# A time-mixing layer with routed experts: grouped expert numbers, a reordered routing head with one-hots on half-precision pairs, and the bias product's pick on the weights' side

## The chip, the cores and the metric

The kernel runs on one core of a Trainium2 chip. Its time is the device time of one execution in microseconds (us). A core has five engines with a queue of their own each: PE (TensorE, matrix products and transposes into PSUM), DVE (VectorE), ACT (ScalarE), POOL (GpSimd) and SP (SyncE, which here only issues DMAs). They meet at semaphores: an instruction raises one when it is done, and another queue waits for a count. Each queue runs in order, so everything behind a waiting instruction waits as well.

## What is computed

The input x is 2 x 2048 tokens of 128 values. With xn the layer norm of x, the result is x + s * silu(f).

- s, the time mixing: xm = xn * time_mix + (xn of the token before) * (1 - time_mix); k = exp(min(xm Wk, 60)), v = xm Wv, r = xm Wr. Along time, wkv is a decayed sum of k*v and sum_k one of k (decay exp(-exp(time_decay)) per channel, the token itself weighted by exp(time_first)); s = (sigmoid(r) * wkv / sum_k) Wo.
- f, eight experts with the best one taken: e = argmax(xn Wg + bg) of the token; h = relu(xn W1[e] + b1[e]) with 512 values; f = h W2[e] + b2[e].

All of it is float32.

## The kernel before, in words

**Layer norm and gate.** The 4096 tokens are 32 tiles of 128 (NT = 32), in two halves of 16 (one for each of the two sequences), and 8 column blocks of 512. DVE takes the statistics (L462), ACT the square root (`deviation`, L697), DVE finishes rstd and nbias, and POOL, ACT and DVE normalise tiles between them (L401, L708, L496). PE transposes a block of four tiles (`transposes(k)`, L870), ACT copies it to `xnT` (L715) and multiplies by time_mix (`mix_here`, L721), DVE adds the shifted part (`mix_shifted`, L509). PE forms the gate's logits (`logits`, L879), ACT copies them (L727), PE transposes them back to tokens (`logits_by_token`, L888). SP stores the normalised rows to `xn_rows` in device memory, behind the loads of W1 and W2.

**Routing head, mostly on DVE.** For each half, `pick_experts` (L538 to L546) finds the best expert of each token as a one-hot `oh` and its running counts `cum`. PE's `ranks` (L898 to L904) turns them into the rank of each token within its expert. `place_rows` (L555 to L560) splits the rank into a tile number and a row within the tile. Tokens of one expert fill tiles of 128 places of their own: 39 tiles ("slots") are enough for every distribution (SLOTS = 39, NS = 40 with padding). `rows_onehot` (L566) compares each token's row with 0 to 127, 16 tiles at a time; L590 and L592 compare its slot with 0 to 39 and multiply by the token's number. A product of the two one-hots over the 32 tiles on PE (L956) gives, for every place, which token belongs there. From it DVE makes `gidx`, the indices to gather (L604, L605), `etab`, the expert of each slot (L607 to L610), and `sidx`, the indices to scatter to (L611 to L617).

**Projections.** `kvr(m)` is one f32 product of 512 columns, 24 in all (k, v and r of each sequence, four blocks each). PE runs INV_AFTER = 12 of them, then the inverse product, then up to EARLY = 13, and the others one per slot in the expert loop. ACT copies each (`copy_kvr`). `cap_keys` (L599) is the min with 60 over one sequence on DVE; `exp_k` and `scale_k` follow on ACT. `attend(q)` is DVE's scan and division for block q, eight of them, about 9 us each.

**Expert loop.** For slot s, POOL gathers 128 rows of `xn_rows` with an indirect DMA (L425) eight slots ahead, and scatters the rows of slot s-2 to `g_rows` (L432): 78 indirect DMAs, in the order gather, scatter, gather, scatter. PE transposes the gathered rows (L962), forms h^T in four products with the weights `w1e` (L970), and in `layer2` adds the bias product (L978) and four products with W2 (L983). ACT copies the transposed rows (L776), applies relu with the bias b1 (L784) and copies the result to `gout` (L793). SP copies the slot's W1 from `w1` to `w1e` in SBUF (L316). PE, ACT and SP each read the slot's expert from `etab` into a register, one value per slot (`value_load`). After the last scatter, SP loads `g_rows` back, ACT applies silu, DVE multiplies by s and adds x, and SP stores.

**b2's bias.** b2 is split on POOL into three bf16 parts that sum to the f32 value (L406 to L413). The parts are multiplied with the one-hot `same_row` into `pick2`, which has 8 x 128 columns (L416). The bias product has a matrix of ones as its stationary operand and, as its moving one, the 128 columns of `pick2` at the expert.

The functions that the diff touches:

## Time and profile before

| | |
|---|---|
| median of 3 runs | 178.77 us (177.44 to 179.81) |
| the profiled execution | 178.4 us, its span 176.6 us |
| PE / weight loads / DVE / ACT / POOL busy | 139.9 / 108.9 / 120.6 / 110.8 / 116.8 us |
| first and last gather issued | 44.62 / 143.06 us |
| last scatter issued | 157.12 us |

A row of the trace has the start in us, the time in us, the engine, the line of the kernel, the operation, output <- inputs, the shape, and how many merged. In brackets stand the engine's idle time just before it and what ended that. Where merged rows overlap, the time is from the first start to the last end.

### The profile page before, as it was taken

The page shows a single profiled execution, that of the slowest core. Times are in us where ns is not written, and L with a number is a line of the kernel's source. Part 1 is how long each engine was busy: PE and PEld are TensorE (multiplying, and loading weights), DVE is VectorE, ACT ScalarE, POOL GpSimd, SP SyncE. Part 2 cuts the span into 40 slices and gives each one's busy share as a digit, 9 for nine tenths or more (in the row PEclk, how much of TensorE's full clock was granted, in tenths as well). Part 3 has the DMA queues.
Part 4 walks back from the last instruction along what each step waited for, and adds up shares of the span by engine and source line. Part 5 has one row for each costly group of instructions (what it writes and reads, how often), then busy time and mean ns, then how long its engine had stood idle before and what let it go on. Part 6 is the DMA issues. An engine that isn't in the chain of part 4 may idle for free.

```text
span 176.6 us, 3662 instructions
## 1 busy us (share of the span) xinstructions
PE 139.9 (79%) x960; PEld 108.9 (62%) x960; DVE 120.6 (68%) x217; ACT 110.8 (63%) x330; POOL 116.8 (66%) x162
## 2 busy tenths in 40 slices
PE   7996878898489999999999999999989799400000
PEld 2443444344158787878989999998989789300000
DVE  1497788999999999999997999996000000000893
ACT  2426994775648868669897767676747466601540
POOL 6879799200787777887787878787777777760000
PEclk9999999999858999999999999999999999975555
DMA  3963999900234343334244445454544553115996
GB/s 97 286 163 81 370 311 304 341 30 0 88 117 137 114 158 129 129 106 163 94 164 153 168 142 179 143 181 135 168 168 139 150 161 126 46 59 172 291 293 195
DMA packets 28419, 28.49 MB, mean 161 GB/s; under 512 B 3096, under 2 KB 20112, under 8 KB 28400
## 3 DMA queue, kind: packets, MB, share of 16 engines
q1 hardware_dynamic: 25328, 23.14, 40.9%
q0 software_dynamic: 2496, 5.12, 10.1%
q8 instruction: 9, 0.15, 0.3%
q10 hardware_dynamic: 576, 0.01, 0.2%
q14 instruction: 10, 0.08, 0.2%
HBM read 11.27 MB, written 6.75 MB: 102 GB/s over the span
## 4 chain that ended last, share of the span: by engine, by line
PE 31%; POOL 25%; DMA 13%; DVE 13%; issue 9%; ACT 3%; ACTq 1%; SPq 1%; POOLq 1%; DVEq 0%
POOL g_rows L432 13%; PE ps L970 10%; POOL xg L425 8%; PE ps L983 8%; DMA xg<-xn_rows,gidx 6%; PE ps L917 6%; DMA wg<-in_L_ffn_Wg 3%; DMA kT<-g_rows 3%; PE ps L879 2%; DVE kT L675 2%; PE ps L962 2%; DVE kT L680 2%; PE ps L994 2%; POOL ser L390 1%; DMA g_rows<-gout,sidx 1%
## 5 line engine op out<-in xcount | busy, mean ns | idle before, releaser
L425 POOL DMA_INDIRECT xg<-xn_rows,gidx x39 | 45.7, 1171 | 24.1 <-DVE gidx L605 12.6
L784 ACT ACTIVATE ohhi_hidif<-ps,b1T 128x128 f32<-128x128 f32 x156 | 44.9, 377 | 20.8 <-PE ps L970 20.3
L432 POOL DMA_INDIRECT g_rows<-gout,sidx x39 | 44.3, 1137 | 11.9 <-issue 8.5
L983 PE MATMUL ps<-w,ohhi_hidif 128*128 x312 | 43.3, 282 | 0.4 <-ACT ohhi_hidif L784 0.4
L970 PE MATMUL ps<-xgT,w1e 128*128 128x128 f32 x312 | 42.7, 281 | 0.2 <-ACT xgT L776 0.2
L983 PEld LDWEIGHTS ps<-w,ohhi_hidif 128*128 128x128 f32 x312 | 38.0, 192 | 4.5 <-issue 4.1
L970 PEld LDWEIGHTS ps<-xgT,w1e 128*128 128x128 f32 x312 | 39.2, 197 | 1.1 <-issue 0.6
L675 DVE TENSOR_TENSOR kT<-kT,xn_sb 128x512 f32<-128x512 f32 x8 | 5.5, 688 | 41.5 <-ACT kT L848 41.4
L917 PE MATMUL ps<-xmT,wT 128*128 128x512 f32 x48 | 24.6, 629 | 3.1 <-DVE xmT L509 3.1
L776 ACT COPY xgT<-ps 128x128 f32<-128x128 f32 x39 | 11.5, 296 | 6.8 <-PE ps L962 6.8
L962 PE MATMUL ps<-ident,xg 128*128 128x128 f32 x39 | 11.5, 295 | 3.5 <-DMA xg<-xn_rows,gidx 3.5
L646 DVE RECIPROCAL ohlo<-ohlo 128x256 f32<-128x256 f32 x8 | 14.0, 1744 | 0.0
L651 DVE RECIPROCAL ohlo<-ohlo 128x256 f32<-128x256 f32 x8 | 13.9, 1738 | 0.0
L858 PE MATMUL ps<-ones 128*128 128x512 bf16 x46 | 12.7, 444 | 1.0 <-POOL ones L337 1.0
L917 PEld LDWEIGHTS ps<-xmT,wT 128*128 128x128 f32 x48 | 8.3, 196 | 8.1 <-issue 7.8
L793 ACT COPY gout<-ps 128x128 f32<-128x128 f32 x39 | 11.5, 294 | 1.8 <-PE ps L983 1.2
L848 ACT ACTIVATE kT<-kT 128x512 f32<-128x512 f32 x8 | 5.0, 630 | 10.8 <-DMA kT<-g_rows 10.7
L462 DVE BATCH_NORM_STATS2 stats<-x_sb 128x6 f32<-128x128 f32 x32 | 7.3, 279 | 5.7 <-DMA x_sb<-in_L_attn_x 5.7
L634 DVE TENSOR_TENSOR_SCAN z<-a,z,kT 128x512 f32<-128x512 f32 x8 | 10.2, 1278 | 0.0
L637 DVE TENSOR_TENSOR_SCAN z<-a,z,vT 128x512 f32<-128x512 f32 x8 | 10.1, 1259 | 0.0
L858 PEld LDWEIGHTS ps<-ones 128*128 128x128 bf16 x46 | 5.0, 111 | 8.1 <-issue 3.3
L962 PEld LDWEIGHTS ps<-ident,xg 128*128 128x128 f32 x39 | 5.7, 147 | 6.6 <-DMA xg<-xn_rows,gidx 5.8
(150 smaller groups left out, 207.7 us busy)
## 6 DMA issues: line engine op xcount, KB each, us to landing
w1e<-w SPq DMA_DIRECT2D x39, 256.0 KB
x_sb<-in_L_attn_x SPq DMA_DIRECT2D x8, 256.0 KB, 5.9
w<-in_L_ffn_W SPq DMA_DIRECT2D x1, 2048.0 KB, 9.4
xn_rows<-xn_sb SPq DMA_DIRECT2D x2, 1024.0 KB, 13.0
kT<-g_rows SPq DMA_DIRECT2D x8, 256.0 KB, 5.2
out_x<-kT SPq DMA_DIRECT2D x8, 256.0 KB, 2.8
xg<-xn_rows,gidx POOLq DMA_INDIRECT x39, 3.0
g_rows<-gout,sidx POOLq DMA_INDIRECT x39, 2.5
```

The lines of the kernel that those rows point to most:

```text
L425: g.indirect_dma_start(xg[j][:, :], None, xn_rows, bass.IndirectOffsetOnAxis(gidx[:, s:s + 1], 0)).then_inc(gathered[j], 16)
L432: g.indirect_dma_start(g_rows, bass.IndirectOffsetOnAxis(sidx[:, s:s + 1], 0), gout[j][:, :], None).then_inc(scattered[j], 16)
L646: v.reciprocal(rden[:, half_a], den[:, half_a]).then_inc(dve_step, 1)
L651: v.reciprocal(rden[:, half_b], den[:, half_b]).then_inc(dve_step, 1)
L776: s.copy(xgT[n % 2][:, :], psXg[n % 2][:, 0:P]).then_inc(layer1_in, 1)
L784: last = s.activation(hidT[n % 2][:, cols], psH[n % 2][:, cols], ACT.Relu, bias=b1T[:, bass.ds(e * HC + c, 1)])
L793: s.copy(gout[n % RING][:, :], psYe[n % 2][:, 0:P]).then_inc(g_ready, 1)
L858: t.matmul(psS[:, :], ones[:, :], ones[:, 0:1].to_broadcast([P, BLK]), start=True, stop=True)
L917: last = t.matmul(bank_of(m)[:, :], wT[:, w, :], xmT[:, c * BLK:(c + 1) * BLK], start=True, stop=True)
L962: t.transpose(psXg[n % 2][:, 0:P], xg[n % RING][:, :], ident[:, :]).then_inc(xgT_ps, 1)
L970: last = t.matmul(psH[n % 2][:, cols], w1e[n % 2][:, cols], xgT[n % 2][:, :], start=True, stop=True)
L983: last = t.matmul(psYe[n % 2][:, 0:P], hidT[n % 2][:, cols], w2[:, bass.ds(e * HC + c, 1), :].rearrange("p o d -> p (o d)"), start=False, ...
```

## The change

1. **Grouped expert numbers.** A class `Experts` loads eight values of `etab` into eight registers at once, on PE, ACT and SP, where each slot had a load of its own.
2. **Routing head.** `deviation(1)` comes one copy earlier on ACT. `split_bias` (b2's three parts) moves from POOL to DVE, ahead of `pick_experts(0)`. On PE, transposes(7) goes ahead of ranks(0), and logits(7) ahead of the weight transposes; ACT copies the logits ahead of the weights. The mixing of block 3 comes ahead of `pick_experts(1)` and that of block 4 behind it. `lo_h`, `hi_h` and the token numbers are held twice in pairs of f16, and the one-hots are written over pairs, all operands f16. The second half of `ohlo` is made in two parts, and the inverse product waits for each part apart. It runs after 8 projections instead of 12, and EARLY is 12 instead of 13. `cap_keys(0)` moves from ahead of DVE's wait for the product to behind `gidx` and `etab`; two of the four `exp_k` of sequence 0 move into the expert loop.
3. **Bias.** b1 is loaded once; only b2 is split. ACT makes `sel`, for each expert a 96 x 128 bf16 matrix with ones in the expert's rows. It is the stationary operand of the bias product, and the split b2 the moving one. `same_row`, `pick2` and their POOL instructions go.

```diff
-INV_AFTER = 3 * NBB
-EARLY = 3 * NBB + 1
+INV_AFTER = 2 * NBB
+EARLY = 3 * NBB
+class Experts:
+    def __init__(self, eng, name, etab):
+        self.eng, self.name, self.etab, self.of = eng, name, etab, []
+    def fetch(self):
+        n = len(self.of)
+        regs = [self.eng.alloc_register(f"{self.name}_{n + i}") for i in range(GROUP)]
+        self.eng.load(regs, self.etab[0:1, n:n + GROUP])
+        self.of += [self.eng.snap(r, donate=True, min_val=0, max_val=E - 1) for r in regs]
+    def fetch_for(self, n):
+        if n % GROUP == 0 and n < NS:
+            self.fetch()
...
+            experts = Experts(sp, "sp_expert", etab)
             for n in range(SLOTS):
-                e = sp.value_load(etab[0:1, n:n + 1], min_val=0, max_val=E - 1)
+                experts.fetch_for(n)
...
-            step.link(g.memset(same_row[:, :], 0.0))
-            for m in range(0, P, BQ):
-                ins = g.affine_select(out=same_row[:, :], ...)
...
-            step.link(g.tensor_copy(bias_part[:, 0, :, :], bias_nat[:, :, :]))
...
-            g.tensor_tensor(pick2[:, :, :], bias_rows[:, 1, :].unsqueeze(1).to_broadcast([BK, E, P]),
-                            same_row[0:BK, 0:E].unsqueeze(2).to_broadcast([BK, E, P]), ALU.mult
-                            ).then_inc(bias_ready, 1)
...
-                return v.tensor_tensor(ohlo[:, t, :], iota_q[:, :].unsqueeze(1).to_broadcast([P, HN, P]),
-                                       lo_h[:, t].unsqueeze(2).to_broadcast([P, HN, P]), ALU.is_equal)
+            pairs = lambda a: a.rearrange("p (j two) -> p j two", two=2).unsqueeze(1)
+            grid_of = lambda a: a.rearrange("p n (j two) -> p n j two", two=2)
+            def rows_onehot(n0, n1):
+                shape = [P, n1 - n0, P // 2, 2]
+                return v.tensor_tensor(grid_of(ohlo[:, n0:n1, :]), pairs(iota_q[:, :]).to_broadcast(shape),
+                                       lo_h[:, n0:n1, :].unsqueeze(2).to_broadcast(shape), ALU.is_equal)
+            def split_bias():
+                dve.wait_ge(ld_bias, 16 * 4)
+                step.link(v.tensor_copy(b2_part[:, 0, :], b2_nat[:, :]))
+                step.link(v.tensor_tensor(b2_rest[:, 0, :], b2_nat[:, :], b2_part[:, 0, :], ALU.subtract))
...
+                for j in range(3):
+                    rows = slice(j * BQ, (j + 1) * BQ)
+                    last = v.tensor_copy(b2_rows[rows, :], b2_part[rows, j, :])
+                last.then_inc(bias_ready, 1)
             dve.wait_ge(omt_ready, 1)
             mix_shifted(0)
             mix_shifted(1)
+            split_bias()
             pick_experts(0)
             mix_shifted(2)
             place_rows(0)
-            rows_onehot(0)
+            rows_onehot(0, HN)
+            mix_shifted(3)
             pick_experts(1)
-            mix_shifted(3)
+            mix_shifted(4)
             place_rows(1)
...
-            step.link(v.tensor_tensor(is_hi[:, :, :], iota_s[:, :].unsqueeze(1).to_broadcast([P, NT, NS]),
-                                      hi_h[:, :].unsqueeze(2).to_broadcast([P, NT, NS]), ALU.is_equal))
-            v.tensor_tensor(ohhi[:, :, :], is_hi[:, :, :], tokc[:, :].unsqueeze(2).to_broadcast([P, NT, NS]), ALU.mult)
-            rows_onehot(1).then_inc(onehots, 1)
+            shape = [P, NT, NS // 2, 2]
+            step.link(v.tensor_tensor(grid_of(is_hi), pairs(iota_sh[:, :]).to_broadcast(shape),
+                                      hi_h[:, :, :].unsqueeze(2).to_broadcast(shape), ALU.is_equal))
+            v.tensor_tensor(grid_of(ohhi), grid_of(is_hi), tokc_h[:, :, :].unsqueeze(2).to_broadcast(shape),
+                            ALU.mult).then_inc(onehots, 1)
+            rows_onehot(HN, HN + HN // 2).then_inc(onehots, 1)
+            rows_onehot(HN + HN // 2, NT).then_inc(onehots, 1)
...
-            cap_keys(0)
             dve.wait_ge(inv_ps, 1)
...
-            mix_shifted(4)
+            cap_keys(0)
             step.link(v.tensor_tensor(pad_f[:, 1, :], padrow[:, :], pad_f[:, 0, :], ALU.mult))
...
+            act.wait_ge(consts, 1)
+            for j in range(3):
+                rows = slice(j * BQ, (j + 1) * BQ)
+                s.copy(sel[rows, :, :], ident[rows, j * BQ:j * BQ + E].unsqueeze(2).to_broadcast([BQ, E, P])
+                       ).then_inc(sel_ready, 1)
             act.wait_ge(ld_dec, 16 * 2)
...
             copy_xnT(0)
+            deviation(1)
             copy_xnT(1)
-            deviation(1)
...
-            for m in range(EARLY):
+            for m in range(INV_AFTER):
                 copy_kvr(m)
-                if m < NBB:
-                    mix_here(NBB + m)
-                if m == INV_AFTER - 1:
-                    for q in range(NBB):
-                        exp_k(q)
-                    scale_k(0)
-            copy_xgT(0)
+                if m < NBB - 1:
+                    mix_here(NBB + 1 + m)
+            s.activation(sqrt_eps[:, :], eps[:, :], ACT.Exp)
+            for m in range(INV_AFTER, EARLY):
+                if m == EARLY - 1:
+                    copy_xgT(0)
+                copy_kvr(m)
+            exp_k(0)
+            scale_k(0)
+            exp_k(1)
...
-            pe.wait_ge(onehots, 1)
-            for n in range(NT):
-                last = t.matmul(psG[:, 0:NS], ohlo[:, n, :], ohhi[:, n, :], start=(n == 0), stop=(n == NT - 1))
+            for upto, tiles in enumerate((range(HN), range(HN, HN + HN // 2), range(HN + HN // 2, NT)), 1):
+                pe.wait_ge(onehots, upto)
+                for n in tiles:
+                    last = t.matmul(psG[:, 0:NS], ohlo[:, n, :], ohhi[:, n, :], start=(n == 0), stop=(n == NT - 1))
...
-                t.matmul(psYe[n % 2][:, 0:P], ones[0:BK, :],
-                         pick2[:, bass.ds(e, 1), :].rearrange("p o d -> p (o d)"), start=True, stop=False)
+                t.matmul(psYe[n % 2][:, 0:P], sel[:, bass.ds(e, 1), :].rearrange("p o t -> p (o t)"), b2_rows[:, :],
+                         start=True, stop=False)
```

In the loop, PE and ACT call `experts.fetch_for(n + 4)` at the end of slot n, so that a group is loaded four slots before its first use.

## Rows read from the trace of the kernel before

**Rows 1.** The chain that ended last, shares of the span by engine.
```profile
PE 31%; POOL 25%; DMA 13%; DVE 13%; issue 9%; ACT 3%; ACTq 1%; SPq 1%; POOLq 1%; DVEq 0%
```

**Rows 2.** POOL's instructions in order of time, columns as described above.
```profile
44.62 1.25 POOL L425 DMA_INDIRECT xg<-xn_rows,gidx  x1 [12.56 <-DVE gidx L605]
...
50.64 2.65 POOL L425 DMA_INDIRECT xg<-xn_rows,gidx  x1 [0.30 <-issue]
...
62.43 1.01 POOL L432 DMA_INDIRECT g_rows<-gout,sidx  x1 [0.30 <-ACT gout L793]
...
157.12 0.97 POOL L432 DMA_INDIRECT g_rows<-gout,sidx  x1 [0.30 <-issue]
```

**Rows 3.** Groups: count, busy us, mean ns, idle us before and its releaser.
```profile
L425 POOL DMA_INDIRECT xg<-xn_rows,gidx x39 | 45.7, 1171 | 24.1 <-DVE gidx L605 12.6
L432 POOL DMA_INDIRECT g_rows<-gout,sidx x39 | 44.3, 1137 | 11.9 <-issue 8.5
```

**Rows 4.** ACT's copies of the first and the last slot's result.
```profile
56.78 0.29 ACT L793 COPY gout<-ps 128x128 f32<-128x128 f32 x1
...
152.49 0.27 ACT L793 COPY gout<-ps 128x128 f32<-128x128 f32 x1 [1.18 <-PE ps L983]
```

**Rows 5.** Windows: us, busy of PE, PEld, DVE, ACT, POOL; clock, DMA, GB/s.
```profile
50.00:88.00 38.00, 38.00 (x262) 31.02 (x261) 38.00 (x47) 28.83 (x93) 30.91 (x24) 0.95 0.38 124
88.00:125.00 37.00, 36.45 (x315) 35.14 (x314) 33.05 (x41) 27.48 (x106) 29.22 (x25) 1.00 0.46 160
125.00:157.00 32.00, 24.73 (x212) 23.44 (x210) 0.00 (x0) 18.97 (x69) 24.44 (x25) 0.99 0.39 127
```

**Rows 6.** The inverse product and DVE's first reading of it, in time.
```profile
42.86 0.98 PE L956 MATMUL ps<-ohhi_hidif,ohlo 128*128 128x40 f16 x32 [0.37 <-DVE ohlo L566]
43.88 0.20 DVE L604 TENSOR_SCALAR upper_half<-ps 128x40 f32<-128x40 f32 x1
```

**Rows 7.** Second half's deviation on ACT, and DVE's first reading of logits.
```profile
16.46 0.59 ACT L715 COPY xnT<-ps 128x512 f32<-128x512 f32 x1 [0.31 <-PE ps L870]
...
16.94 0.31 ACT L697 ACTIVATE std<-var,eps 128x16 f32<-128x16 f32 x1
...
22.62 0.29 DVE L538 TENSOR_REDUCE lmax<-ps 128x16 f32<-128x128 f32 x1 [1.44 <-PE ps L888]
```

**Rows 8.** The start: ACT's first function and deviation, POOL's copy of gate weights.
```profile
6.05 0.20 ACT L700 ACTIVATE dec<-tdec 128x1 f32<-128x1 f32 x1 [1.58 <-DMA tfir<-in_L_attn_time_first]
...
8.65 0.21 POOL L381 COPY wgpad<-wg 128x32 f32<-128x32 f32 x1 [0.49 <-DMA wg<-in_L_ffn_Wg]
...
10.49 0.31 ACT L697 ACTIVATE std<-var,eps 128x16 f32<-128x16 f32 x1 [2.50 <-DVE var L473]
```

**Rows 9.** Window ahead of the first gather (columns as in rows 5).
```profile
37.00:38.00 1.00, 1.00 (x3) 0.38 (x2) 0.93 (x3) 0.94 (x2) 0.00 (x0) 1.00 0.00 0
```

**Rows 10.** Routing head in time: DVE's chain, and POOL's `pick` product.
```profile
25.20 0.89 DVE L546 TENSOR_TENSOR_SCAN cum<-going,oh 128x128 bf16<-128x128 f32 x1
...
28.04 4.02 POOL L416 TENSOR_TENSOR pick<-bias_rows,same_row 96x1024 bf16<-96x1024 bf16 x1
...
30.62 0.29 DVE L538 TENSOR_REDUCE lmax<-ps 128x16 f32<-128x128 f32 x1 [0.30 <-PE ps L888]
...
31.27 0.94 DVE L541 TENSOR_TENSOR wsel<-wsel,first 128x128 f32<-128x128 f32 x1
...
34.30 0.28 DVE L555 TENSOR_TENSOR rsel<-ps,oh 128x128 f32<-128x128 f32 x1
...
37.59 1.49 DVE L590 TENSOR_TENSOR ohhi_hidif<-iota_s,hi_h 128x1280 f16<-128x1280 f32 x1
...
40.52 2.28 DVE L566 TENSOR_TENSOR ohlo<-iota_q,lo_h 128x2048 f16<-128x2048 f16 x1
```

**Rows 11.** PE's first projections (three of two passes each), in time.
```profile
30.68 2.84 PE L917 MATMUL ps<-xmT,wT 128*128 128x512 f32 x6
```

**Rows 12.** The cap on DVE and the gather issued under it, in time.
```profile
66.36 1.22 DVE L599 TENSOR_SCALAR kT<-kT 128x2048 f32<-128x2048 f32 x1
...
66.62 1.79 POOL L425 DMA_INDIRECT xg<-xn_rows,gidx  x1 [0.30 <-issue]
```

More of the change, by code:

```diff
@@ L102, in mixture_kernel @@
         lgT = sb("lgT", [P, BATCH, BLK])
-        bias_nat = sb("bias_nat", [BK, 2, P])
-        bias_r = sb("bias_r", [BK, 2, 2, P])
-        bias_part = sb("bias_part", [BK, 3, 2, P], BF16)
-        bias_rows = sb("bias_rows", [BK, 2, P], BF16)
+        b1_nat = sb("b1_nat", [BQ, P])
+        b2_nat = sb("b2_nat", [BK, P])
+        b2_rest = sb("b2_rest", [BK, 2, P])
+        b2_part = sb("b2_part", [BK, 3, P], BF16)
+        b2_rows = sb("b2_rows", [BK, P], BF16)
+        sel = sb("sel", [BK, E, P], BF16)
         b1T = sb("b1T", [P, BQ])
-        same_row = sb("same_row", [P, BQ], BF16)
-        pick2 = sb("pick2", [BK, E, P], BF16)
         tmix = sb("tmix", [P, 1])
@@ L831, in _ @@
                     copy_kvr(EARLY + n)
-                if n < NBB - 1:
-                    scale_k(n + 1)
+                if n < NBB - 2:
+                    exp_k(n + 2)
+                if 1 <= n < NBB:
+                    scale_k(n)
                 if EXP_AFTER <= n < EXP_AFTER + NBB:
@@ L933, in _ @@
             logits(5)
+            transposes(7)
             ranks(0)
-            transposes(7)
             logits(6)
+            logits(7)
             pe.wait_ge(ld_proj, 16 * 4)
@@ L996, in project @@
                 last.then_inc(s_ps, 1)
[L998 to L1000 removed]
+            experts = Experts(pe, "pe_expert", etab)
             for m in range(INV_AFTER, EARLY):
@@ L1006, in _ @@
             pe.wait_ge(bias_ready, 1)
-            pe.wait_ge(same_row_ready, 1)
+            pe.wait_ge(sel_ready, 3)
             pe.wait_ge(ld_w2, 16)
-            picked = expert(0)
+            experts.fetch_for(0)
             for n in range(SLOTS):
@@ L1018, in _ @@
                 if n:
-                    layer2(n - 1, before)
-                before = picked
-                if n + 1 < SLOTS:
-                    picked = expert(n + 1)
+                    layer2(n - 1)
+                experts.fetch_for(n + GROUP // 2)
                 q, r = divmod(n - PROJECT_AFTER, PROJECT_EVERY)
@@ L1025, in _ @@
                     project(q)
-            layer2(SLOTS - 1, before)
+            layer2(SLOTS - 1)
 _INS = ['L0_attn_x', 'L0_attn_time_decay', 'L0_attn_time_first', 'L0_attn_time_mix', 'L0_attn_Wk', 'L0_attn_Wv',
```

78 lines of the change are left out of this document (35 added, 43 removed).

## The prediction

> **What bounds the kernel now.** I read the chain of waits first. By engine it gives PE 31% and POOL 25% of the span, so it names no single bound [rows 1]; in time, it runs over PE from 49 to 88 us and over POOL after that. I checked that against POOL's own list, since POOL issues all 78 indirect DMAs of the expert loop. Between the first gather (44.62 us) and the end of the last scatter (157.12 + 0.97 = 158.09 us) POOL is idle only 0.30 us before each instruction, whatever releaser is named; the reader is to see this constant 0.30 [rows 2]. In groups: 45.7 + 44.3 = 90.0 us of work and 78 gaps make 113.5 us [rows 3], which is that stretch. So POOL never waits in the loop. PE and ACT stay ahead: row block 0 is copied out at 57.07 us and scattered from 62.43, 5.4 us later; block 38 is copied at 152.76 and scattered from 157.12, 4.4 us later [rows 2, 4]; in between the lead is larger. The named PE chain is only the other way to walk back. The end is therefore: first gather + 113.5 us of POOL + 18.5 us of tail (158.09 to 176.6), and the profiled run adds 1.8 us around its span (178.4); it lies 0.4 below the median of 178.77.
>
> Two things can move that sum: when the first gather starts, and how long POOL's instructions last. On the second: after 125 us, with DVE idle, 25 POOL instructions take 24.44 us, 0.98 each; in 50 to 88 us 24 take 30.91, and in 88 to 125 us 25 take 29.22 [rows 5]. DVE's work costs POOL 7.4 and 4.8 us there, and 90.0 - 78 x 0.98 = 13.6 us in all.
>
> **The head: when does the first gather start?** It waits for the two steps on the inverse product, after DVE's chain [rows 6]. I go through that chain in the order of time.
>
> Start: ACT's three `sel` copies have 1024 elements each. From 0.59 us for 512 [rows 7] and 0.27 to 0.29 for 128 elements [rows 4] I extrapolate about 1.0 us each, 3.0 in all. ACT idles 1.58 us up to 6.05, behind a table load that ends at 4.46; the copies end at 7.5, the decay's exponentials at 8.1 instead of 6.5, the next table load at 9.4; the deviation asks for it at 10.49, and POOL asks for the decay behind its copy at 8.65, at 8.8 [rows 8]. Cost nothing; if a second table load (1.28) came in, 0.4 to 0.6 us, as 9.4 becomes 10.7 and the exponentials 9.4. POOL's five `same_row` instructions go and two copies come, but POOL waits until 8.65 for a weight load anyway: nothing. Two fewer loads on SP bring the weight and row transfers some 0.6 us forward; no DMA moves between 37 and 38 us, so the normalised rows are stored by 37, and that is the floor for the first gather [rows 9].
>
> Moved `deviation(1)`: it runs at 16.94 behind a copy from 16.46; ahead of that, it runs at 16.1, as its input is there by then. DVE's second set of factors, and POOL's second normalising batch behind it, come 0.8 us earlier [rows 7]. `split_bias` is put on DVE there. Eight instructions on at most 96 x 128, by the 0.20 [rows 6] to 0.29 us [rows 7] of DVE's small ones, are 1.6 to 2.3 us, with POOL competing up to 2.7. DVE idles 1.44 us before the first logits arrive at 22.62, plus the 0.8 gained: 2.2. I take nothing, bound +0.5. Its new wait for the bias loads is passed long before, since those loads stand ahead of the big weight loads on SP.
>
> First half's routing: with the bias split and the 4.02 us `pick` product gone, POOL is quiet from 23 us. While it worked, L541 of half two took 0.94 us, ending just behind `pick`, and half one's scan L546 took 0.89 [rows 10]. The reduction of the same 128 values takes 0.29 [rows 7]. I take L541 at 0.30 (bounds 0.29, no competition left, and 0.94, none of it POOL's doing) and the scan at 0.45 (between 0.29 and 0.89, nearer the reduction because both read 128 values once): 0.9 us sooner for half one, 0.6 for half two. PE had transposes(7) behind ranks(0) and the four weight transposes ahead of logits(7); now transposes(7) at 25.0, ranks(0) 25.6, logits(6) and (7) 25.8 to 27.6, ACT's copy to 28.35, transposed logits at 29.1. DVE: mix(2), placing, 16 one-hot tiles and mix(3) end at 29.1 too, if the one-hots run at double rate. Half two starts at 29.1 instead of 30.62 and its scan ends at 31.5 instead of 33.74. But ranks(1) stands behind three projections on PE (2.84 us [rows 11], from the copied `wT` at 29.2), so DVE gets its ranks at 32.5 instead of 34.30: **1.8 us**. Bounds: 1.0 (L541 stays slow, `split_bias` overshoots) and 2.3 (PE not in the way).
>
> One-hots: today 2048 elements take 2.28 us and 1280 take 1.49 each, 5.2 us together [rows 10]. One operand of each is either 32-bit or a single value repeated; now all operands are 16-bit and adjacent in pairs. No row shows this form. It is bounded by 2.28 (no gain) and by 1.22 us, at which DVE takes 2048 elements of one 32-bit operand [rows 12]. I take the fast end, as all that kept pairs out goes: fixed part 0.16, half the rest, hence 0.85 + 0.74 + 0.61 + 0.69 = 2.9 us, gain **2.3**. The Trainium skill (VectorE: DVE Perf Modes, The perf-mode tier table) lists 1224 ns against 2293 ns for a 16-bit and a 32-bit `tensor_tensor` of 2048 elements; our 2.28 agrees with its slow figure, and by its fast one the sum is the one taken here.
>
> Inverse product: today 32 matmuls start behind the last one-hot and DVE reads 1.08 us after it. Now 24 lie under the last quarter's one-hot and 8 remain: 0.98/4 + 0.14 = 0.4, gain **0.7**. PE has eight instead of twelve projections ahead of it and is free at 32.4 (behind ranks(1)) + 5 x 0.86 = 36.7 us, while `ohhi` is ready at 37.4. The other four follow behind it and lie where PE today has nothing, from 43.84 us until the first gather lands.
>
> First gather: 44.62 - 1.8 - 2.3 - 0.7 = 39.8, some 3 us above the floor of 37. In times: ranks read at 32.5, the unchanged 3.29 us of small steps (34.30 to 37.59 today), `ohhi` at 37.4, last one-hot at 38.7, DVE reads the product at 39.1, POOL starts 0.74 later as today.
>
> **The loop.** Grouped expert numbers: five loads of eight on PE, ACT and SP in place of 39 single ones. No load shows in the rows. Behind SP's stand the copies of `w1e`, behind PE's the next block's products, behind ACT's its copies; POOL waits for the last of these only through a block that is copied out late. The lead of at least 4.4 us over the scatters [rows 4] covers it; without that cover, it would be one load's time, five times. One projection more in the loop (0.86 us) and two exponentials more on ACT (0.65 each) have the same cover. The bias matmul stays one bf16 load and one 128-column product: nothing. `cap_keys(0)`, 1.22 us, moves from ahead of the first gather to 1.1 to 2.3 us behind it, where the second gather is being issued; mix(4), 0.75, leaves that place. At its other place, 66.36, the gather issued at 66.62 took 1.79 us, 0.8 over its quiet time [rows 12]. I add **+0.8** (0 to +1.5). ACT starts exp_k(0) later, so attention starts some 0.8 us later relative to the gathers; DVE's load on POOL stays the same in amount and shifts in phase: 0, with +-1.5 from the spread of 7.4 and 4.8. The Trainium skill (SBUF — State Buffer, Who interferes with whom) says that DVE in a two-port mode and GpSimd exclude each other for a whole instruction. By that, the cap holds the second gather for 0.75 us, near the 0.8 of the row, and this part of the change speaks against it.
>
> **Sum.** -1.8 - 2.3 - 0.7 + 0.8 = -4.0: span 172.6, execution 174.4 against 178.4, and **174.8 us** against the median.
>
> **Rivals.** (A) The forecast: chance 0.60; own range 173.3 to 176.3.
> (B) More: ranks early (+0.5), cap finds POOL between reads (+0.8), phase as in 88 to 125 us (about +0.7): -6.0, 172.8. For: excess differs by half between the stages [rows 5]. 0.17.
> (C) One-hots don't speed up. Then 2.3 is lost, and the half ahead of `pick_experts(1)` costs 1.0 more: -0.7, 178.1. For: no row shows the pair form. 0.08.
> (D) Only part of the head: `split_bias` held by POOL's normalising, a table load more at the start, ranks late: 1.7 lost, 176.5. 0.10.
> (E) Slower: DVE and POOL meet worse. The place is the eight attention blocks; the price per meeting is that of the gather at 50.64, 2.65 instead of 0.98. Two such in each block, 16 x 1.67 = 26.7, against 13.6 today, is +13.1, net +9.1: 187.9. It is slower than before once the excess grows by 4.0 beyond the forecast, by 2% from 7.6. Against: from 88 to 125 us the four blocks cost 4.8 us together [rows 5], 1.2 each and not 3.3. 0.05.
>
> **Numbers.** Two per cent is 3.6 us, about what a measurement of this kernel can tell from no change. Two thirds of A (0.40) and B lie beyond it: faster 0.57. The rest of A, C and D: 0.38 within. E: 0.05. The range 172.3 to 178.3 holds A, C, D and most of B.
>
> **What would show it.** Right: 128 x 1280 `ohhi` at 0.8 us and the quarter of `ohlo` near 0.65; half two's reduction near 29; second ranks near 32.5; first gather near 39.8; every POOL idle in the loop still 0.30; last scatter 113 to 115 us after the first gather. Wrong: a gather waiting for the stored rows, gaps over 0.30 before scatters (PE, ACT or the number loads set the pace), `ohlo` at 1.1 us for a quarter, or POOL's total well off 90.8 us. A PE that is busier or idler alone shows nothing.

## The result: 173.25 us, a ratio of 0.9746

The changed kernel takes 173.25 us (median of 10 runs, 172.85 to 174.06), the kernel before 177.78 beside it (10 runs). The ratio is 0.9746, with a 95% interval of 0.9712 to 0.9780. The forecast was 174.8 us; the measured time lies inside its range of 172.3 to 178.3, and the measured ratio applied to the 178.77 us of the forecast is 174.2. The profiled execution has a span of 171.5 us against 176.6, and 173.36 us in all.

One remark on all times below: ratios leave out runs that lie over 1.5% above the fastest of their kernel, and where a kernel's runs spread or fall into two groups that trims the slower ones, so the median of all its runs stands beside the ratio.

### The profile after

POOL's indirect DMAs in groups (count, busy us, mean ns of one, idle us before), answering to [rows 3]:

```profile
L424 POOL DMA_INDIRECT xg<-xn_rows,gidx x39 | 44.9, 1152 | 28.3 <-DVE gidx L624 16.7
L431 POOL DMA_INDIRECT g_rows<-gout,sidx x39 | 45.2, 1159 | 11.9 <-issue 9.4
```

Some of them in order of time, answering to [rows 2]:

```profile
39.17 1.25 POOL L424 DMA_INDIRECT xg<-xn_rows,gidx  x1 [16.70 <-DVE gidx L624]
40.72 1.60 POOL L424 DMA_INDIRECT xg<-xn_rows,gidx  x1 [0.30 <-issue]
...
151.77 0.97 POOL L431 DMA_INDIRECT g_rows<-gout,sidx  x1 [0.30 <-issue]
```

The first gather starts at 39.17 us instead of 44.62, 5.45 sooner. The 78 instructions take 44.9 + 45.2 = 90.1 us, as before (90.0), and every one is still issued 0.30 us behind the last. The last scatter ends at 152.74 us, 5.35 sooner, and the tail is 18.8 us (18.5 before). So between these two executions the gain is the head's, carried through the loop one to one. ACT's copy of a block still ends ahead of its scatter, by 3.62 us at the least (4.36 before).

DVE's head chain in order of time, answering to [rows 6, 10, 11] (`L535` is the second half's first reduction, `L552` its reading of the ranks, `L623` the reading of the inverse product):

```profile
28.61 0.29 DVE L535 TENSOR_REDUCE lmax<-ps 128x16 f32<-128x128 f32 x1
...
29.26 0.29 DVE L538 TENSOR_TENSOR wsel<-wsel,first 128x128 f32<-128x128 f32 x1
...
31.77 0.29 DVE L552 TENSOR_TENSOR rsel<-ps,oh 128x128 f32<-128x128 f32 x1
...
35.09 0.82 DVE L608 TENSOR_TENSOR ohhi_hidif<-iota_sh,hi_h 128x1280 f16<-128x1280 f16 x1
35.94 0.82 DVE L610 TENSOR_TENSOR ohhi_hidif<-ohhi_hidif,tokc_h 128x1280 f16<-128x1280 f16 x1
36.69 1.28 DVE L567 TENSOR_TENSOR ohlo<-iota_q,lo_h 128x1024 f16<-128x1024 f16 x2
38.44 0.20 DVE L623 TENSOR_SCALAR upper_half<-ps 128x40 f32<-128x40 f32 x1 [0.47 <-PE ps L989]
```

The reader sees three gains. The ranks are read at 31.77 instead of 34.30. The one-hots take 37.97 - 35.09 = 2.88 us instead of 5.21. And DVE reads the product 0.47 us behind its last one-hot instead of 1.08. In the kernel before, the cap filled that time:

```profile
42.72 1.22 DVE L599 TENSOR_SCALAR kT<-kT 128x2048 f32<-128x2048 f32 x1
```

It ended at 43.94 us, about when the product did (43.84). So a product that was done sooner could pay only with the cap moved as well. That is read from the row; no run splits the product with the cap in its old place.

### The profile page after: what moved, and what is told of

The parts are those of the page before. It is cut to its first block, busy times and chain, and to the rows that moved or that the text cites. A ratio compares the mean times of both kernels' runs of the same rounds, so it can differ in the third digit from the quotient of the medians.

```text
span 171.5 us, 3320 instructions
## 1 busy us (share of the span) xinstructions
PE 138.3 (81%) x960; PEld 108.4 (63%) x960; DVE 118.2 (69%) x226; ACT 113.4 (66%) x333; POOL 108.6 (63%) x150
## 4 chain that ended last, share of the span: by engine, by line
PE 41%; DVE 17%; DMA 16%; POOL 9%; issue 6%; ACT 5%; SPq 1%; ACTq 1%; POOLq 1%; DVEq 0%
PE ps L1003 15%; PE ps L1017 12%; PE ps L949 7%; DMA xg<-xn_rows,gidx 7%; POOL g_rows L431 6%; DMA x_sb<-in_L_attn_x 3%; POOL xg L424 3%; DMA kT<-g_rows 3%; PE ps L1028 3%; DVE stats L461 2%; DVE kT L694 2%; ACT ohhi_hidif L809 2%; DVE kT L699 2%; PE ps L995 2%; DMA w1e<-w 2%
## 5 line engine op out<-in xcount | busy, mean ns | idle before, releaser
L424 POOL DMA_INDIRECT xg<-xn_rows,gidx x39 | 44.9, 1152 | 28.3 <-DVE gidx L624 16.7
L809 ACT ACTIVATE ohhi_hidif<-ps,b1T 128x128 f32<-128x128 f32 x156 | 44.9, 379 | 18.4 <-PE ps L1003 17.5
L431 POOL DMA_INDIRECT g_rows<-gout,sidx x39 | 45.2, 1159 | 11.9 <-issue 9.4
L1017 PE MATMUL ps<-w,ohhi_hidif 128*128 x312 | 43.3, 282 | 0.4 <-ACT ohhi_hidif L809 0.4
L1003 PEld LDWEIGHTS ps<-xgT,w1e 128*128 128x128 f32 x312 | 38.7, 195 | 1.4 <-issue 1.1
L949 PE MATMUL ps<-xmT,wT 128*128 128x512 f32 x48 | 23.9, 612 | 0.0
```

What stands on the lines that cost most here:

```text
L424: g.indirect_dma_start(xg[j][:, :], None, xn_rows, bass.IndirectOffsetOnAxis(gidx[:, s:s + 1], 0)).then_inc(gathered[j], 16)
L431: g.indirect_dma_start(g_rows, bass.IndirectOffsetOnAxis(sidx[:, s:s + 1], 0), gout[j][:, :], None).then_inc(scattered[j], 16)
L809: last = s.activation(hidT[n % 2][:, cols], psH[n % 2][:, cols], ACT.Relu, bias=b1T[:, bass.ds(experts.of[n] * HC + c, 1)])
L949: last = t.matmul(bank_of(m)[:, :], wT[:, w, :], xmT[:, c * BLK:(c + 1) * BLK], start=True, stop=True)
L1003: last = t.matmul(psH[n % 2][:, cols], w1e[n % 2][:, cols], xgT[n % 2][:, :], start=True, stop=True)
L1017: last = t.matmul(psYe[n % 2][:, 0:P], hidT[n % 2][:, cols], w2[:, bass.ds(e * HC + c, 1), :].rearrange("p o d -> p (o d)"), start=False, ...
```

## Experiments

The last three columns are from one trace of each kernel; the medians are of 6 to 12 runs, those of the kernel before of 10 to 17. "Head" is the time from POOL's first normalising instruction to the first gather. It takes out the start of the program, where the load of the gate weights lands between 7.7 and 8.9 us from run to run and shifts all that follows.

| kernel | median us (before beside it) | ratio, 95% | first gather | head | POOL's 78 |
|---|---|---|---|---|---|
| before | 177.78 | | 44.62 | 30.70 | 90.0 |
| changed | 173.25 (177.78) | 0.9746 (0.9712 to 0.9780) | 39.17 | 26.00 | 90.1 |
| old one-hots | 174.68 (177.72) | 0.9860 (0.9806 to 0.9913) | 42.40 | 29.05 | 87.9 |
| single loads | 173.13 (177.72) | 0.9694 (0.9633 to 0.9755) | 39.35 | 25.81 | 89.9 |
| bias on POOL | 173.42 (177.72) | 0.9783 (0.9728 to 0.9837) | 40.02 | 26.74 | 89.1 |
| cap late | 171.45 (177.72) | 0.9658 (0.9590 to 0.9726) | 39.63 | 25.82 | 87.5 |
| delay in the changed | 173.15 (177.11) | 0.9793 (0.9748 to 0.9838) | 39.29 | 26.05 | 90.3 |
| delay in the one before | 177.68 (177.11) | 0.9898 (0.9841 to 0.9954) | 43.96 | 30.68 | 90.5 |
| no attention | 167.24 (177.11) | 0.9391 (0.9331 to 0.9451) | 40.94 | 26.82 | 78.2 |
| old order | 174.28 (177.11) | 0.9843 (0.9798 to 0.9887) | 41.27 | 27.61 | 89.1 |
| changed, again | 172.86 (177.01) | 0.9749 (0.9711 to 0.9787) | 39.93 | 26.19 | 89.2 |
| cap late, again | 173.16 (177.01) | 0.9727 (0.9668 to 0.9786) | 39.42 | 25.80 | 90.2 |
| product in one | 172.74 (177.01) | 0.9746 (0.9700 to 0.9792) | 39.80 | 26.59 | 89.1 |
| pairs in the one before | 176.54 (177.01) | 0.9977 (0.9950 to 1.0004) | 43.22 | 29.50 | 89.0 |

The heads of kernels whose program is the same up to there (changed twice, single loads, cap late twice, delay, no attention) lie between 25.80 and 26.82; the two of the kernel before (one with the delay, which stands behind the head) are 30.70 and 30.68. So a head's difference under 1 us is read from the rows inside it, not from this column.

### Old one-hots

```diff
-                return v.tensor_tensor(grid_of(ohlo[:, n0:n1, :]), pairs(iota_q[:, :]).to_broadcast(shape),
-                                       lo_h[:, n0:n1, :].unsqueeze(2).to_broadcast(shape), ALU.is_equal)
+                return v.tensor_tensor(ohlo[:, n0:n1, :], iota_q[:, :].unsqueeze(1).to_broadcast([P, n1 - n0, P]),
+                                       lo_h[:, n0:n1].unsqueeze(2).to_broadcast([P, n1 - n0, P]), ALU.is_equal)
```
(and the same for `is_hi` with `iota_s` and `hi_h`, and for `ohhi` with `tokc`)

> The changed kernel with only the one-hots in their old form (one value repeated, 32-bit slot and token numbers); order, split of the inverse product and everything else stay new. Theory (the pair form runs at double rate and DVE's head chain sets the first gather): the first half's one-hots take 2.28 instead of 1.23 us, so the second half's reduction starts at 29.7 instead of 28.6; slot one-hots 1.49 instead of 0.82 each, quarters 1.22 instead of 0.66 each; first gather at 39.17 + 1.1 + 1.3 + 1.1 = 42.6, time 3.4 us above the changed kernel (176.7 if that is at 173.25). Rival 1 (the order alone brings the gain): under 1 us above. Rival 2 (the loop is not paced by POOL): the first gather moves by 3.4 and the time by less than half of it.

DVE in order of time, in this kernel:

```profile
26.70 2.29 DVE L567 TENSOR_TENSOR ohlo<-iota_q,lo_h 128x2048 f16<-128x2048 f16 x1
29.57 0.28 DVE L535 TENSOR_REDUCE lmax<-ps 128x16 f32<-128x128 f32 x1
...
35.87 1.49 DVE L608 TENSOR_TENSOR ohhi_hidif<-iota_s,hi_h 128x1280 f16<-128x1280 f32 x1
37.39 1.49 DVE L610 TENSOR_TENSOR ohhi_hidif<-ohhi_hidif,tokc 128x1280 f16<-128x1280 f16 x1
38.80 2.35 DVE L567 TENSOR_TENSOR ohlo<-iota_q,lo_h 128x1024 f16<-128x1024 f16 x2
```

The durations are the expected ones. The same operation on the same 2048 values takes 2.29 us where one operand repeats a single value, and 1.23 where it repeats a pair. The head grows by 3.05 us (3.4 expected). The time grew less: 174.68 to 177.72 is 0.983 in medians, against 0.9746, about 1.5 us; the ratios give 2.0. In the traced run POOL's sum was 2.2 us lower, which took up most of the rest. Rival 1 (under 1 us) falls. By its number rival 2 (the time moves by less than half) comes near, but its mechanism doesn't hold: POOL's idle time is 0.30 us before every instruction here too. That the sum fell because the head came later is what the delays below test.

### Single loads

```diff
-GROUP = 8
+GROUP = 1
```

> The changed kernel with the expert numbers loaded one by one again on PE, ACT and SP (group of 1). Theory (POOL paces the loop, the other engines are at least 4 us ahead): no change, within 0.3 us, and POOL's idle time stays 0.30 before every instruction. Rival (PE paces the loop in the projection phase, as the chain of waits names it): 39 loads on PE at 0.05 to 0.1 us each, 2 to 4 us more.

The median is 173.13 against 173.25, the traced span 171.3 against 171.5, POOL's sum 89.9 against 90.1 and its idle time the same 0.30 at each instruction. The six runs lie from 171.4 to 176.0 us, wider than the changed kernel's, so the medians alone couldn't show less than a microsecond; the trace does. The loads themselves are recorded in the traces. A single one takes 0.30 us on PE's queue and a load of eight 0.60, in all 12.0 us here against 3.7 in the changed kernel. These 8 us in PE's queue don't reach the end, so the rival falls, though each load costs more than the 0.05 to 0.1 us that it supposed. Grouping the numbers is worth nothing here that can be measured.

### Bias on POOL

```diff
+            step.link(g.tensor_copy(b2_part[:, 0, :], b2_nat[:, :]))
...
+            g.tensor_tensor(pick2[:, :, :], b2_rows[:, :].unsqueeze(1).to_broadcast([BK, E, P]),
+                            ones[0:BK, 0:E].unsqueeze(2).to_broadcast([BK, E, P]), ALU.mult).then_inc(bias_ready, 1)
...
-            split_bias()
             pick_experts(0)
```

> The changed kernel with the split of b2 back on POOL behind its normalising, followed by a product of 96 x 1024 as the old pick (its output is not used); the split is taken off DVE. Theory (POOL and DVE exclude each other in the head): the products L538 of both halves take 0.7 to 0.95 instead of 0.29 us, the first scan 0.9 instead of 0.42; ranks(0) 0.8 later, the second half's reduction 0.8 later, its product 0.6 longer; first gather about 1.3 to 1.6 us later, time 1.3 to 1.6 above the changed kernel. Rival (taking the split off DVE frees as much as POOL's work costs): within 0.4.

POOL's product and the DVE instruction that meets it, from this kernel's trace:

```profile
25.61 1.89 POOL L430 TENSOR_TENSOR pick<-b_rows,ones 96x1024 bf16<-96x1024 bf16 x1
...
26.03 1.51 DVE L570 TENSOR_SCALAR hi_up<-rank 128x16 f32<-128x16 f32 x1
```

The size was about half of what I expected and the place another. The two-input products of `pick_experts` took 0.38 and 0.29 us and the scan 0.42, not 0.7 to 0.95. But a 16-value `tensor_scalar`, 0.17 us in the changed kernel, lasted 1.51 and ended at 27.54, just behind POOL's product (27.50). The head is 0.74 us longer, near what same programs differ by, but this one wait is direct: a DVE instruction stands still until POOL's product has ended. Against it stands what the split costs on DVE. Without it the first half's reduction starts 8.69 us behind POOL's first normalising instruction (21.97), with it 9.38 (22.55), so 0.7 us of the 1.34 come back. POOL's product was shorter too (1.89 us against 4.02 in [rows 10]), so this experiment prices a smaller disturbance than the old one; the pairs in the kernel before, below, show where the 4.02 came from.

### Old order

```diff
             copy_xnT(0)
-            deviation(1)
             copy_xnT(1)
+            deviation(1)
...
-            transposes(7)
             ranks(0)
+            transposes(7)
             logits(6)
-            logits(7)
...
             last.then_inc(wT_ps, 1)
+            logits(7)
             logits_by_token(1)
```
(on ACT, the copy of the weights again ahead of the copy of the logits, mix_here(3) ahead of copy_xnT(6), mix_here(4) last)

> The changed kernel with the old order on PE and ACT: deviation(1) behind the second copy, ranks(0) ahead of transposes(7), logits(7) and its copy behind the weight transposes and theirs. Theory: DVE's second factors 0.7 us later, the second half's reduction 1.1 us later (29.7 instead of 28.6), first gather 1.1 to 1.5 us later; POOL's sum between 87.5 and 90.1 by the phase that results; time -1 to +1.5 against the changed kernel. Rival (order is free, as PE's projections stand ahead of ranks(1) anyway): first gather within 0.4 us.

DVE's second reduction waits again, as in [rows 10] (0.30 there):

```profile
30.71 0.29 DVE L535 TENSOR_REDUCE lmax<-ps 128x16 f32<-128x128 f32 x1 [1.10 <-PE ps L920]
```

It starts at 30.71 (17.05 behind the first normalising instruction) against 28.61 (15.44): 1.6 us, and the head is 1.6 longer (1.1 to 1.5 expected), so the rival of a free order falls. The wait of 1.10 us for PE's transposed logits shows who is late. With the bias split in front of the first reduction, that one now also starts at 23.56 instead of 22.55, of which 0.49 is the later start of this run, since the split begins only at 20.83: the earlier `deviation(1)` makes room for part of it. One thing keeps its new place here: the load of the exponential's table, which ACT makes at 24.96 us in the kernel before and at 36.76 in the changed one.

### Product in one

```diff
-            for upto, tiles in enumerate((range(HN), range(HN, HN + HN // 2), range(HN + HN // 2, NT)), 1):
+            for upto, tiles in enumerate((range(NT),), 3):
```

> The changed kernel with the inverse product waiting for the last one-hot, its 32 matmuls together. Theory: DVE reads the product 1.05 us after the last one-hot instead of 0.47: first gather 0.6 us later, time 0.6 later give or take POOL's sum. Rival (the product's start is not the gate): no shift of the first gather.

DVE's reading of the product in this kernel:

```profile
39.06 0.20 DVE L623 TENSOR_SCALAR upper_half<-ps 128x40 f32<-128x40 f32 x1 [1.07 <-PE ps L989]
```

DVE waits 1.07 us behind its last one-hot instead of 0.47, so the split of the product is worth 0.60 us of the head. In the time (172.74, ratio 0.9746) it can't be told from the changed kernel: the interval is half a per cent wide on either side.

### Pairs in the kernel before

```diff
-                return v.tensor_tensor(ohlo[:, t, :], iota_q[:, :].unsqueeze(1).to_broadcast([P, HN, P]),
-                                       lo_h[:, t].unsqueeze(2).to_broadcast([P, HN, P]), ALU.is_equal)
+                return v.tensor_tensor(grid_of(ohlo[:, t, :]), pairs(iota_q[:, :]).to_broadcast(shape),
+                                       lo_h[:, t, :].unsqueeze(2).to_broadcast(shape), ALU.is_equal)
```
(and the same for the slots' one-hots, with nothing else of the change)

> The kernel before with the one-hots on pairs of f16 alone. Theory (each part of the change needs the others): the one-hots take 2.9 instead of 5.2 us and end at 40.5 instead of 42.8, but PE has twelve projections ahead of the inverse product and its last one ends at about 42.4, so the first gather comes at about 44.2 instead of 44.6, and the time falls by 0.4. The first half's faster one-hots change nothing, as the second half's logits arrive at 30.6. Rival (DVE's chain alone sets the first gather): 42.3, time 2.3 us less.

PE's remaining projections and the product, then DVE, in order of time:

```profile
33.67 7.96 PE L926 MATMUL ps<-xmT,wT 128*128 128x512 f32 x18
41.47 0.97 PE L965 MATMUL ps<-ohhi_hidif,ohlo 128*128 128x40 f16 x32
```

```profile
31.07 0.29 DVE L545 TENSOR_TENSOR wsel<-wsel,first 128x128 f32<-128x128 f32 x1
...
38.50 1.22 DVE L574 TENSOR_TENSOR ohlo<-iota_q,lo_h 128x2048 f16<-128x2048 f16 x1
39.64 1.22 DVE L608 TENSOR_SCALAR kT<-kT 128x2048 f32<-128x2048 f32 x1
42.48 0.20 DVE L613 TENSOR_SCALAR upper_half<-ps 128x40 f32<-128x40 f32 x1 [1.62 <-PE ps L965]
```

The one-hots are done at 39.7 us, 3.1 sooner than before, but PE starts the product at 41.47, when its twelfth projection has left it. The head is 1.2 us shorter where 0.4 was expected. The time is 0.23% shorter, about 0.4 us, with an interval that just reaches no change (0.9950 to 1.0004); where the rest of the head's gain went, one trace of each kernel can't say. The pair form, which is worth 3.05 us of head inside the change, is worth 1.2 without the rest of it. This is the clearest reading of the case: the parts of the change aren't additive, because in the kernel before PE's queue came free for the last product only 0.3 us ahead of DVE's last one-hot (42.49 and 42.80 us), so PE becomes the later one as soon as DVE gains more than that.

The expectation also held that the first half's faster one-hots change nothing, and that is where it missed. DVE's first one-hots and POOL's `pick` product start together, in the kernel before and then in this one:

```profile
28.02 2.29 DVE L566 TENSOR_TENSOR ohlo<-iota_q,lo_h 128x2048 f16<-128x2048 f16 x1
28.04 4.02 POOL L416 TENSOR_TENSOR pick<-bias_rows,same_row 96x1024 bf16<-96x1024 bf16 x1
```

```profile
27.83 1.23 DVE L574 TENSOR_TENSOR ohlo<-iota_q,lo_h 128x2048 f16<-128x2048 f16 x1
27.84 2.97 POOL L420 TENSOR_TENSOR pick<-bias_rows,same_row 96x1024 bf16<-96x1024 bf16 x1
```

POOL's product takes what DVE's one-hots take and 1.73 or 1.74 us more, and 1.89 where it met none (bias on POOL). So it stood still under the one-hots. In the kernel before it then held DVE's L541 of the second half to 0.94 us [rows 10]; here it ends at 30.81, before that instruction, which takes 0.29. That is 0.65 of the 0.8 us that the expectation lacked, and PE's projections behind the ranks start that much sooner.

### No attention

```diff
-                v.tensor_scalar(z[:, :, 0:1], z[:, :, BLK:BLK + 1], keep[:, q:q + 1], None,
-                                ALU.mult).then_inc(dve_step, 1)
...
+                v.reciprocal(rw[q % 2][:, :], rT[:, here]).then_inc(rw_ready, 1)
```

> The changed kernel with the scans, products and divisions of attention left out; each block keeps one reciprocal of 512 values from r into the projection's input, so the output is not the reference's. Theory (POOL paces the loop; DVE's two-input work costs it 13.9 us): POOL's 78 instructions take 78 x 0.98 = 76.3 us plus about 1.3 for the stretch before attention, 77.6; the time falls by about 12.5 us to 160.7, and the last scatter is still released by POOL's own pace (idle 0.30). Rival (PE paces the loop from 45 to 88 us, as the chain of waits names it): the slots of that stretch keep 2.87 us each, POOL shows gaps over 0.30, and the time falls by 5 us or less.

POOL's groups, and two of its instructions in order of time:

```profile
L424 POOL DMA_INDIRECT xg<-xn_rows,gidx x39 | 39.7, 1017 | 29.1 <-DVE gidx L624 17.5
L431 POOL DMA_INDIRECT g_rows<-gout,sidx x39 | 38.5, 986 | 16.6 <-ACT gout L786 8.4
```

```profile
83.78 0.99 POOL L431 DMA_INDIRECT g_rows<-gout,sidx  x1 [1.53 <-ACT gout L786]
...
139.43 0.97 POOL L431 DMA_INDIRECT g_rows<-gout,sidx  x1 [2.05 <-ACT gout L786]
```

The first half of the theory holds: POOL's 78 instructions take 78.2 us (77.6 expected), so DVE's attention is what costs POOL 12 us. The second half doesn't. The time falls by 6.0 us only (6.3 by the ratios). From the first gather to the end of the last scatter it is 106.3 us, 7.2 less than in the changed kernel, and the first gather came 1.8 us later in this trace, a delay that attention has no part in. The 7.2 are not 12 because now POOL does wait. Its idle time less the one wait for the numbers is 29.1 - 17.5 + 16.6 = 28.2 us, against 28.3 - 16.7 + 11.9 = 23.5 in the changed kernel, so 4.7 more, at the end of the projections (83.78) and over the last five scatters, for blocks that ACT hasn't copied out. PE is busy 23.64 of the 24 us from 121 to 145 there. So neither theory was right as put. POOL paces the loop of the real kernel, and PE's own pace lies only about 7 us below it.

### A delay ahead of attention

```diff
+            dve.wait_ge(k_ready, 1)
+            v.tensor_reduce(fill[:, 0:1], x_sb[:, :, :].rearrange("p n d -> p (n d)")[:, 0:800], AX.X, ALU.max)
             dve.wait_ge(decay_ready, 1)
             for q in range(NB):
```
(in the kernel before, the reduction alone, of 1150 values)

> The changed kernel with one useless DVE instruction more (a reduction of 800 values, one input, about 1.0 us) between the last mixing and the first attention block; its result is not used. In the runs so far POOL's 78 instructions took 90.1 us where attention starts 4.7 us behind the first gather, and 87.5 to 87.9 where it starts 5.5 to 6.0 us behind. Theory (the phase between DVE's blocks and POOL's instructions sets what they cost each other): attention starts 5.6 to 5.8 us behind, POOL's sum falls to 87.5 to 88.2, and the time falls by 2 to 2.5 us though work was added. Rival 1 (the lower sums came from the edits themselves, cap and one-hots, not from the phase): sum stays at 90, time unchanged. Rival 2 (DVE's delay costs): up to 1 us slower.

> The kernel before with one useless DVE reduction (1150 values, about 1.35 us) ahead of the first attention block, which then starts 5.5 us behind the first gather instead of 4.2. Theory (phase): POOL's sum falls from 90.0 to about 87.5 and the time by 2 to 2.5 us, to about 175.4. Rival (the phase matters only together with the change's edits): sum stays at 90, time within 0.3.

Neither came as the theory has it. With attention starting 5.6 us behind the first gather, the changed kernel's POOL sum was 90.3 us and its median 173.15; with 5.5 us, that of the kernel before was 90.5 and the median of all eight runs 177.68 beside 177.11. Its runs form two groups, three at 174.7 to 175.7, which is where the theory put them, and five at 177.6 to 178.3, from which the trace comes; its ratio holds only the first three. One program with one delay gave both. So the lag at the start doesn't by itself set what the two engines cost each other; that it makes the better group more frequent isn't excluded, as no run of the kernel before without the delay lies below 175.77. In the changed kernel none of the six runs with the delay was better. What the delay does show there: about a microsecond more of DVE work ahead of attention costs nothing that these runs can tell. The median didn't move, and the ratio is half a per cent higher with an interval that overlaps the changed kernel's.

### The cap behind the mixings

```diff
-            cap_keys(0)
             step.link(v.tensor_tensor(pad_f[:, 1, :], padrow[:, :], pad_f[:, 0, :], ALU.mult))
...
             mix_shifted(7)
+            cap_keys(0)
```

> The changed kernel with the cap of sequence 0's keys behind the last two mixings on DVE, so that it no longer lies where the second gather is issued. Theory (the cap locks POOL out for its 1.23 us wherever it lies, and costs POOL the part that meets an instruction): the second gather takes 1.1 to 1.3 instead of 1.60 us, a later one 0.5 to 0.8 more; attention starts 1 us later; time within 0.5 us. Rival (the cap's place costs 0.8 us outright): 0.5 to 0.8 us faster than the changed kernel.

> The changed kernel with the cap of the keys behind the last mixings, a second time, beside the changed kernel. Its first runs gave 0.9658 of the kernel before, and its trace a sum of POOL's instructions of 87.5 us. Theory (the better meeting of DVE's blocks with POOL's instructions is frequent with this order): 1.0 to 1.8 us faster than the changed kernel, POOL's sum again near 87.5. Rival (the sum varies from run to run by 2.5 us with any order, and the first result was one of them): within 0.6 us of the changed kernel.

The second run of the same kernel stood beside the changed kernel:

> The changed kernel once more, to stand beside the others of this call on one chip. Expected: 0.9746 of the kernel before, first gather 39.2 to 39.9 (the gate weights' load lands between 7.9 and 8.6 us from run to run), POOL's sum between 87.5 and 90.5 us.

In both runs the second gather took 1.36 to 1.37 us instead of 1.60. Against 1.11 in the kernel before it is 0.49 longer in the changed kernel, and half of that goes when the cap moves and a mixing stands in its place. The rest differs. POOL's gathers in the first run, and in the second run of the same code:

```profile
L424 POOL DMA_INDIRECT xg<-xn_rows,gidx x39 | 43.3, 1109 | 28.3 <-DVE gidx L624 16.7
```

```profile
L424 POOL DMA_INDIRECT xg<-xn_rows,gidx x39 | 46.0, 1179 | 28.3 <-DVE gidx L624 16.7
```

43.3 against 46.0 us with the same program: that is nearly all of the 2.8 us between the two spans (168.7 and 171.5). Attention starts 5.4 us behind the first gather in both, so here too the lag isn't what differs. Of the twelve runs of this kernel, four lie at 170.1 to 170.7 and eight at 172.4 to 173.9; all sixteen of the changed kernel lie from 172.1 to 174.7. It may reach the better group more often, but beside the changed kernel the ratio was 0.9727 (0.9668 to 0.9786) against 0.9749. I don't count it as a version that beats the changed one.

## Why the prediction held, and where it missed

**What bounds the kernel: right, with a limit that I hadn't worked out.** The constant 0.30 in POOL's list stayed, and the gain of the head came out at the end (5.45 and 5.35 us). Two parts taken as free because of the lead were free (single loads; one more projection and two more exponentials in the loop). But I called PE's chain "only the other way to walk back". The run without attention shows it as a second bound about 7 us lower. The register loads, which no row of before showed, take 0.30 us each on PE and are covered as said.

**The start: not forecast.** Of the 5.45 us, 0.75 are none of the change's. POOL's first normalising instruction ran at 13.17 instead of 13.92, behind a gate-weight load that landed sooner, which differs from run to run. ACT's `sel` copies took 3.17 us as worked out (3.0) and ended at 7.65, and no second table load came.

**Ranks, 1.8 forecast: right, with one step missed.** 34.30 to 31.77 is 2.53, less the 0.75 of the start 1.78. Most reasons held: L541's successor at 29.26 takes 0.29 and the first scan 0.42, and the ranks stood on PE directly behind three projections. The old order alone costs 1.6. What missed is `split_bias`, taken at nothing with a bound of 0.5. It took 2.71 us and ended at 22.52, while PE had the transposed logits ready at 21.82, so the first reduction, right behind it at 22.55, came 0.7 us late. The second half hardly paid for it: its logits were ready on PE at 28.58 and DVE came at 28.61, so the two met as forecast (both at 29.1), 0.3 us later once the 0.75 of the start is added back.

**One-hots, 2.3 forecast: right.** 2.33 measured (5.21 to 2.88). The choice of the fast end was supported by no row of before, and 1.23 us for 2048 values stands at it. That the one-hots of the first half had held POOL's product up was not seen. The Trainium skill (Vector Engine (DVE) Microarchitecture Reference, section 5.1, "Performance modes — why throughput varies by op and dtype") names the condition: every operand 16 bits wide and of step one or minus one in the innermost dimension, while one element read over and over ran at the single rate. Our two durations, 2.29 with the repeated value and 1.23 with the repeated pair, agree with both halves of it.

**Inverse product, 0.7 forecast: 0.61** in the trace, 0.60 by its own experiment. Right; the cap, which stood in the same place, had to leave it for that.

**Cap and phase, +0.8 forecast: mis-sized.** POOL's sum moved by +0.1, not +0.8. The meeting that I named is there, but smaller (second gather 1.60 instead of 1.11, +0.49, as that gather met a mixing already), and behind it the first attention block cost POOL 0.8 us instead of 2.1. That second part I had put at 0 with +-1.5, so that it came out in the kernel's favour is luck. The term of the sum that was mis-sized is this one, by 0.7 us, inside its bounds.

So the forecast of -4.0 against a measured -4.5 has two errors with one sign: 0.7 of the cap, and 0.75 of the start in the traced run, which the medians don't hold in full. In the trace: -1.78 - 2.33 - 0.61 - 0.75 = -5.47 for the first gather, +0.1 for POOL, +0.3 for the tail, and -5.1 of span.

**How near it was.** The forecast counts from 178.77 us, the median of three runs; ten runs beside the changed kernel gave 177.78. So the ratio puts the change at 174.2 on the forecast's scale, 0.6 below 174.8, while 173.25 as it stands lies just below the own range of A (173.3 to 176.3) and nearer to B's 172.8. The terms decide between them: two of the three that B needs, ranks 0.5 early and a gather that the cap doesn't meet, didn't come.

**Rivals.** (C) falls by the 1.23 us. (D) falls as a whole: the split did come out late, but there was no table load and the ranks came at 31.77. (E) didn't come: POOL's sum stayed. (B) came in its third part at most, the phase, for which POOL's sum has 0.7 less than forecast; sums of 87.5 and 87.9 us stand in the traces of two variants.

**What stays open.** What sets POOL's sum within 87.5 to 90.5 us from run to run. It isn't the lag of attention at the start alone. The traces show the form: most later blocks of attention cost POOL about 1.2 or 1.8 us each, and most of the difference is how much of DVE's first product of the block (k times v, two inputs) is left when a gather is issued. This product, gather and scatter are from the changed kernel:

```profile
98.76 0.68 DVE L651 TENSOR_TENSOR vT<-kT,vT 128x512 f32<-128x512 f32 x1
98.78 1.50 POOL L424 DMA_INDIRECT xg<-xn_rows,gidx  x1 [0.31 <-issue]
100.59 2.02 POOL L431 DMA_INDIRECT g_rows<-gout,sidx  x1 [0.30 <-issue]
```

and these at the same place from the better run with the late cap:

```profile
99.37 0.68 DVE L651 TENSOR_TENSOR vT<-kT,vT 128x512 f32<-128x512 f32 x1
99.82 1.08 POOL L424 DMA_INDIRECT xg<-xn_rows,gidx  x1 [0.30 <-issue]
101.20 2.02 POOL L431 DMA_INDIRECT g_rows<-gout,sidx  x1 [0.30 <-issue]
```

Against 0.97 to 0.99 undisturbed, the scatter pays 1.03 in both. The gather pays 0.53 where 0.66 us of the product are left, and 0.11 where 0.23 are. Both gathers run on into the first scan, which starts 0.60 us behind the product, so the scan isn't the difference. Why a run stays in one pattern for several blocks wasn't settled.

## What to carry to other kernels

Before you trust the engine that a chain names, add up the busy time and the gaps of the queue that issues the work: one that shows the same small gap before every instruction is the pace. A gain ahead of it reaches the end as far as the sum of its work stays the same; here that sum moved by up to 2.8 us between executions, and 3.05 us of head showed as 1.5 to 2.0 in the time. A gain beside it is worth nothing until the pace itself falls, and the next bound may be near. A faster chain pays only as far as the next queue lets it: check what stands ahead of its consumer, as the twelve projections did here, and move that in the same change. And keep repeated 16-bit operands of DVE's two-input instructions in pairs.

## What the runs showed of the hardware that I had not expected

- A DVE `tensor_scalar` on 16 values lasted 1.51 us, until POOL's 1.89 us product on 96 x 1024 values had ended; in the kernel before it was a two-input product that waited. So a small DVE instruction can be stretched by POOL as well.
- It goes the other way too. POOL's product on 96 x 1024 values took 4.02 us over one-hots of 2.29 us on DVE, 2.97 over one-hots of 1.23, and 1.89 with none: DVE's time is added whole. A faster DVE instruction so ends POOL's sooner, and what POOL would have held next runs free.
- DVE's attention lengthens POOL's 78 indirect DMA instructions from 78.2 to 90.1 us. A scatter issued under a scan took 2.02 us instead of 0.99.
- The same program's 78 POOL instructions took 87.5 us in one execution and 90.2 in another, and its span followed, 168.7 and 171.5.
- A load of an expert number from SBUF into a register took 0.30 us on PE's queue, and one of eight numbers 0.60.
- A 4 KB load issued fourth on ACT's queue landed between 5.0 and 6.1 us after its issue in the traces here, and the whole head moved with it.
